# Attention scores that contract over 32 rows instead of 128 with a masked query, in an eight-core transformer decoder on Trainium2

## The chip, the cores and the metric

The kernel runs on all 8 cores of one Trainium2 chip, the same program on each, with 4 of the 32 sequences as a core's own. The time of a run is the device time, in microseconds (us), of the slowest core. Engines are called PE (TensorE: matmuls; PEld is its loading of weights), DVE (VectorE), ACT (ScalarE), POOL (GpSimd) and SP (SyncE, which here only issues DMAs). Matmuls read SBUF and write the eight banks of PSUM.

## The reference, cut to what matters

Two decoder layers over x of 32 sequences x 64 tokens x 128 features. Layer 0 has self attention, cross attention over a context, and an expert network; layer 1 has the same shape with another attention and a quantised convolution. The change lies in the first two attentions, which both have 16 heads of 8 features. Of the second, the 4 key and value heads are each shared by 4 query heads. Self attention is

```python
q, k, v = (qkv[0], qkv[1], qkv[2])
scores = jnp.einsum('bhqd,bhkd->bhqk', q, k) * scale
attn = jax.nn.softmax(scores, axis=-1)
out = jnp.einsum('bhqk,bhkd->bhqd', attn, v)
```

and cross attention computes the same form with K and V from the context. The router of the expert network takes its choice over all tokens of all sequences, so every core runs layer 0 up to the router for all 2048 tokens and only then goes on with its own 256.

## The kernel before, in words

**Items.** The 2048 tokens are 8 pairs of 128-token tiles. An item is one pair in one of the two attentions, so there are 16 items (`ITEMS`): items 0 to 7 are self attention, 8 to 15 (`second(k)`) cross attention, which also runs the output projection and the router. Each item covers 256 tokens, or 4 sequences (`PB`).

**Units.** The 16 heads of an item are 4 groups (`G`) of 4 heads (`HG`). A unit is one group: a [128, 512] tile of scores in one of three PSUM banks (`psS0`, `psS1`, `psQ`, called `scorebank`). Features sit on the 128 partitions: group g owns the 32 partitions 32g to 32g+31 (`SLOT` = 32), and each head has 8 of them. So there are 64 units.

**How scores are made.** `pipe_qk` (ACT) copies K and Q out of PSUM to `kT` and `qT`, [128, 256] each, with their biases. `pipe_masks` (POOL) then writes two expanded tiles of [128, 4 x 256]: `kx` holds K four times, each copy zero outside the 8 rows (modulo 32) of one head of a group; `qx` holds Q four times, copy g zero outside the 32 rows of group g. Both are double-buffered over items (`k % 2`). `pipe_scores` (PE) issues four matmuls per unit, one for each sequence: 64 query columns of `qx` are the weights, and the 4 x 64 columns of `kx` are the moving operand. They contract over all 128 rows, 96 of which are zero on the query side. In float32 a matmul appears in the trace as two records, so a unit is 8. Even sequences write PSUM rows 0 to 63, odd ones 64 to 127.

**The rest of a unit.** `pipe_max` and `pipe_shift` (DVE) take the row maximum and subtract it, `pipe_exp` (ACT) takes the exponential, `pipe_transpose` (PE, L1542) transposes it in four 128x128 pieces, `pipe_probsT` (ACT) copies it out, and `pipe_values` (PE, L1558) multiplies by V. `pipe_back` (L1569) transposes the sums of an item back.

**Order.** All of it is written out by hand. Step i of the loop `STEPS` runs on every engine at once through `pipe_pe`, `pipe_act`, `pipe_dve` and `pipe_pool`: PE makes scores of item i+1 while it transposes and multiplies item i, and ACT and POOL prepare item i+2. DVE interleaves the normalisation of later items (`pipe_stats`, `pipe_apply`, L297) with the maxima and shifts; its reciprocal square roots come from POOL (L290). Each engine takes its instructions in the order written. Waits are on semaphores: `t.mask` counts finished masks, `t.qk` finished copies of K and Q, `t.scores` finished units, `t.shift` finished shifts. A unit may start when the unit three before it is shifted (`wait(pe, t.shift, u - 2)`).

**The first item.** Its query mask is made by DVE, not POOL (`dve_first_mask`, L1418), and PE waits for it through `init.firstmask`.

**Around the pipe.** Before it, PE runs dummy matmuls on `ones` (`keep_clock`, L310). Behind the pipe come the experts, the causal attention of layer 1, its tempered cross attention (scores at L352, whose single-buffered `qx` and `kx` are the first halves of the same tiles) and the convolution.

Of the kernel before, what the change touches and what calls it, by code (L numbers as in the profile page):

```python
# [17 lines left out]
P = 128  # L18
# [68 lines left out]
def build(nc, x_in, ctx_in, packs_in, out):  # L87

    at, width = offsets()
    with ExitStack() as ctx:  # L90
# [53 lines left out]
        qT = sb("qT", [P, TOK])  # L144
        kT = sb("kT", [P, TOK])
        querybias = sb("querybias", [P, G])
        qx2 = sb("qx2", [P, 2, G, TOK])
        kx2 = sb("kx2", [P, 2, HG, TOK])
        qx, kx = qx2[:, 0, :, :], kx2[:, 0, :, :]
# [102 lines left out]
        init = sems("init", "half round ones values late firstmask")  # L252
# [1162 lines left out]
        def dve_first_mask(dve):  # L1415

            wait(dve, t.qk, 2)
            nc.vector.tensor_tensor(qx2[:, 0, :, :], bc(qT[:], 1, 4), bc(w("groupmask"), 2, TOK), ALU.mult).then_inc(init.firstmask.sem, 1)  # L1418

        def pipe_dve(dve, i):  # L1420
# [14 lines left out]
            if i == STEPS[0] + 1:  # L1435
                dve_first_mask(dve)
# [86 lines left out]
        def pipe_scores(pe, k, g):  # L1523

            u = G * k + g
            wait(pe, t.mask, 2 * k + 1)
            if k == 0:
                pe.wait_ge(init.firstmask.sem, init.firstmask.at(1))
            wait(pe, t.shift, u - 2)
            for b in range(PB):  # L1530
                o = 64 * (b % 2)
                last = nc.tensor.matmul(scorebank[u % 3][o:o + 64, (b // 2) * 256:(b // 2) * 256 + 256],  # L1532
                                        qx2[:, k % 2, g, b * S:(b + 1) * S], kx2[:, k % 2, :, b * S:(b + 1) * S], start=True, stop=True)
            last.then_inc(t.scores.sem, 1)
# [142 lines left out]
        def pipe_qk(act, k):  # L1677
# [3 lines left out]
            wait(act, t.mask, 2 * k - 1)  # L1681
            if k == 1:
                act.wait_ge(init.firstmask.sem, init.firstmask.at(1))
            nc.scalar.activation(kT[:], psK[:, TOK:2 * TOK], ACT.Identity, bias=w(p + "_bk")).then_inc(t.qk.sem, 1)  # L1684
            nc.scalar.activation(qT[:], psK[:, 0:TOK], ACT.Identity, bias=w(p + "_bq")).then_inc(t.qk.sem, 1)
# [90 lines left out]
        def pipe_masks(pool, k):  # L1776

            wait(pool, t.scores, G * (k - 1))
            for n, (dst, src, mask) in enumerate(((kx2, kT, "headmask"), (qx2, qT, "groupmask"))):
                wait(pool, t.qk, 2 * k + n + 1)  # L1780
                if k == 0 and n == 1:
                    pool.wait_ge(init.firstmask.sem, init.firstmask.at(1))
                    break
                nc.gpsimd.tensor_tensor(dst[:, k % 2, :, :], bc(src[:], 1, 4), bc(w(mask), 2, TOK), ALU.mult).then_inc(t.mask.sem, 1)  # L1784
# [245 lines left out]
```

## Time and profile before

| what | us |
|---|---|
| median of 3 runs (lowest, highest) | 306.31 (305.78, 306.94) |
| profiled execution: span of its slowest core, core 2 | 305.4 |
| spans of the 8 cores in it | 300.2 to 305.4 |
| PE busy in that span | 275.7 (90%) |
| DVE busy | 218.1 (71%) |
| ACT busy | 164.6 (54%) |
| POOL busy | 107.7 (35%) |

The page gives the time of the profiled execution as the span of its slowest core alone; the median of the runs lies 0.9 us above that span. Busy shares are averages over stages: the pipe of items fills the span from about 6 to 212 us, and the other stages follow.

### The profile page before, as it was taken

The numbers are of one execution on the slowest core, as the hardware profiler recorded it, in microseconds if no ns is written. First come the engines' busy times: TensorE is split into PE (matmuls) and PEld (weight loads), VectorE is DVE, ScalarE is ACT, GpSimd is POOL, SyncE is SP. The second block draws the span as 40 slices with busy tenths as digits, with TensorE's granted clock in tenths as the row PEclk, the third lists the DMA queues.
The fourth block names the chain that finished last, engine by engine and source line by source line (L and its number), as shares of the span: only waits on it lengthen the run. The fifth ranks groups of instructions, "written<-read, shape, count | busy, mean of one in ns | idle before, by whom it ended". The sixth has DMA issues, their size and how long they took to land.

```text
span 305.4 us, 7777 instructions; the slowest of 8 cores (300.2 to 305.4 us)
## 1 busy us (share of the span) xinstructions
PE 275.7 (90%) x3048; PEld 192.7 (63%) x3048; DVE 218.1 (71%) x570; ACT 164.6 (54%) x326; POOL 107.7 (35%) x105
## 2 busy tenths in 40 slices
PE   7469999999999999999999999899798985869992
PEld 4336666666667666766766767687676773548541
DVE  4678776976888898978897977776836742853534
ACT  2226657657656756756656666447704653663032
POOL 2463355255266246346256150000706201420000
PEclk9897999999999999999999999999959999895798
DMA  6998000000000000000000000000000000000000
GB/s 196 329 345 293 14 3 0 2 2 2 3 1 3 2 2 0 3 2 2 1 2 2 3 0 2 2 2 2 2 0 2 0 2 0 2 0 2 1 0 19
DMA packets 1620, 9.57 MB, mean 31 GB/s; under 512 B 176, under 2 KB 560, under 8 KB 1072
## 3 DMA queue, kind: packets, MB, share of 16 engines
q1 hardware_dynamic: 1584, 9.07, 9.1%
q8 instruction: 25, 0.41, 0.6%
q14 instruction: 11, 0.09, 0.1%
HBM read 8.94 MB, written 0.13 MB: 30 GB/s over the span
## 4 chain that ended last, share of the span: by engine, by line
PE 71%; DVE 14%; issue 7%; ACT 3%; DMA 2%; POOL 1%; POOLq 0%; SPq 0%; ACTq 0%; DVEq 0%
PE psS L1532 13%; PE psT L1542 12%; PE psT L1558 11%; PE psQ L1532 6%; PE psV L1519 4%; PE psK L1500 3%; DMA x<-x_tiles 2%; PE psO L1569 2%; PE psK L1501 2%; DVE xn L297 2%; PE psS L1013 2%; PE psS L566 1%; PE psV L917 1%; PE psK L1484 1%; PE psS L352 1%
## 5 line engine op out<-in xcount | busy, mean ns | idle before, releaser
L1699 ACT ACTIVATE probsT<-psT 128x512 f32<-128x512 f32 x64 | 38.2, 597 | 44.9 <-PE psT L1542 44.9
L1532 PE MATMUL psS<-kx,qx 128*64 128x256 f32 x344 | 47.1, 396 | 2.4 <-DVE shifted L1358 2.4
L1692 ACT ACTIVATE probs<-shifted 128x512 f32<-128x512 f32 x64 | 40.1, 627 | 13.7 <-DVE shifted L1358 13.6
L290 POOL TENSOR_TENSOR rstd<-vareps,minus_half 128x2 f32<-128x2 f32 x19 | 13.3, 700 | 91.8 <-DVE vareps L284 66.8
L1558 PEld LDWEIGHTS psT<-probsT,vwide 128*32 128x32 f32 x1024 | 30.7, 109 | 23.6 <-issue 17.9
L1350 DVE TENSOR_REDUCE rowmax<-psS 128x8 f32<-128x512 f32 x43 | 29.5, 685 | 18.8 <-PE psS L1532 18.7
L1542 PE MATMUL psT<-w_A,probs 128*128 128x128 f32 x256 | 42.4, 289 | 0.0
L1558 PE MATMUL psT<-probsT,vwide 128*32 128x64 f32 x1024 | 41.0, 222 | 1.4 <-ACT probsT L1699 1.3
L1784 POOL TENSOR_TENSOR kx<-kT,w_A 128x1024 f32<-128x1024 f32 x16 | 30.3, 1894 | 21.8 <-ACT kT L1684 21.8
L1532 PEld LDWEIGHTS psS<-kx,qx 128*64 128x64 f32 x344 | 21.2, 137 | 17.9 <-issue 8.2
L1542 PEld LDWEIGHTS psT<-w_A,probs 128*128 128x128 f32 x256 | 27.1, 141 | 6.5 <-issue 0.8
L1358 DVE TENSOR_TENSOR shifted<-psS,rowmax 128x512 f32<-128x512 f32 x43 | 29.6, 689 | 1.1
L1784 POOL TENSOR_TENSOR qx<-qT,w_A 128x1024 f32<-128x1024 f32 x15 | 28.4, 1894 | 0.0
L1532 PE MATMUL psQ<-kx,qx 128*64 128x256 f32 x168 | 22.7, 391 | 0.0
L290 POOL TENSOR_TENSOR crstd<-cvareps,minus_half 128x2 f32<-128x2 f32 x8 | 5.5, 692 | 41.1 <-DVE cvareps L284 41.1
L297 DVE TENSOR_SCALAR xn<-x,mv,rstd 128x128 f32<-128x128 f32 x38 | 15.1, 441 | 6.5 <-POOL rstd L290 6.2
L1350 DVE TENSOR_REDUCE rowmax<-psQ 128x8 f32<-128x512 f32 x21 | 14.4, 685 | 4.8 <-PE psQ L1532 4.6
L310 PE MATMUL psK<-ones 128*128 128x256 bf16 x94 | 14.6, 291 | 2.7 <-DVE esums L698 1.3
L1532 PEld LDWEIGHTS psQ<-kx,qx 128*64 128x64 f32 x168 | 10.3, 136 | 7.3 <-issue 4.0
L1358 DVE TENSOR_TENSOR shifted<-psQ,rowmax 128x512 f32<-128x512 f32 x21 | 14.5, 690 | 0.6
L1709 ACT ACTIVATE vwide<-psV 64x256 f32<-64x256 f32 x32 | 12.7, 397 | 2.4 <-PE psV L1519 1.7
L1716 ACT ACTIVATE headsum_T<-psT 128x512 f32<-128x512 f32 x16 | 9.6, 598 | 7.5 <-PE psT L1558 7.5
(306 smaller groups left out, 484.0 us busy)
## 6 DMA issues: line engine op xcount, KB each, us to landing
w_D<-weights_D SPq DMA_DIRECT2D x1, 2608.0 KB, 25.8
w_F<-weights_F SPq DMA_DIRECT2D x1, 1536.0 KB, 11.8
w_C<-weights_C SPq DMA_DIRECT2D x1, 1256.0 KB, 18.4
context<-ctx_T SPq DMA_DIRECT2D x1, 1024.0 KB, 15.0
x<-x_tiles SPq DMA_DIRECT2D x1, 896.0 KB, 7.1
w_E<-weights_E SPq DMA_DIRECT2D x1, 637.5 KB, 26.7
w_A<-weights_A SPq DMA_DIRECT2D x1, 326.0 KB, 3.5
w_B<-weights_B SPq DMA_DIRECT2D x1, 321.5 KB, 12.6
```

The source lines that it names most:

```text
L290: nc.gpsimd.tensor_tensor(b.rstd[:], b.vareps[:], minus_half[:], ALU.pow).then_inc(n.rstd.sem, 1)
L297: nc.vector.tensor_scalar(dst[:, a, :], src(a), b.mv[:, a, 0:1], b.rstd[:, a, :], ALU.subtract, ALU.mult).then_inc(n.normed.sem, 1)
L310: nc.tensor.matmul(bank[:, 0:2 * P], halves[:, 0:P], halves, start=True, stop=True)
L1350: nc.vector.tensor_reduce(rowmax[:, g, :, :].rearrange("p t h -> p (t h)"), scorebank[(G * k + g) % 3][:, :].rearrange("p (r m) -> p r m", ...
L1358: nc.vector.tensor_tensor(shifted[:, g, :].rearrange("p (r m) -> p r m", m=S), scorebank[(G * k + g) % 3][:, :].rearrange("p (r m) -> p r ...
L1532: last = nc.tensor.matmul(scorebank[u % 3][o:o + 64, (b // 2) * 256:(b // 2) * 256 + 256], qx2[:, k % 2, g, b * S:(b + 1) * S], kx2[:, k % ...
L1542: last = nc.tensor.transpose(psT[0][:, q * P:(q + 1) * P], probs[:, g, q * P:(q + 1) * P], ident)
L1558: last = nc.tensor.matmul(sumbank[o:o + SLOT, at_token:at_token + S], vwide[:, k % 2, 2 * a + b, hp, :], probsT[:, g % 2, 2 * a + q, 64 * ...
L1692: nc.scalar.activation(probs[:, g, :], shifted[:, g, :], ACT.Exp, scale=DH ** -0.5).then_inc(t.exp.sem, 1)
L1699: nc.scalar.activation(probsT[:, g % 2, :, :].rearrange("p k n -> p (k n)"), psT[0][:, :], ACT.Copy).then_inc(t.pT.sem, 1)
L1709: nc.scalar.activation(vwide[r, k % 2, :, :, VW * e:VW * e + DH], psV[r, 0:PB * 64].rearrange("p (b q d) -> p b q d", b=PB, d=DH), ACT.Cop ...
L1784: nc.gpsimd.tensor_tensor(dst[:, k % 2, :, :], bc(src[:], 1, 4), bc(w(mask), 2, TOK), ALU.mult).then_inc(t.mask.sem, 1)
```

## The change

The unit's four matmuls take only the 32 partitions of their own group from both operands (`rows`). Each then has 32 active rows instead of 128 and stands in a 32x64 tile of the array at row 32g, instead of a 128x64 tile at row 0. The query side is read straight from the copy of Q, so `qx2`, its mask on POOL (15 instructions) and the first mask on DVE go. Since PE now reads the copy of Q itself, that copy gets two buffers (`qT2`), ACT waits ahead of it until the scores of the item before last are done, and PE waits for `t.qk` as well as for `t.mask`, which now counts one mask for each item. K is masked as before. The order of units and groups stays. The later attentions keep a `qx` of one buffer, filled as before.

```diff
@@ -141,12 +141,13 @@
         xT = xT2[:, 0, :]
         context = sb("context", [P, B * S])
         cT = context[:, 0:TOK]
-        qT = sb("qT", [P, TOK])
+        qT2 = sb("qT2", [P, 2, TOK])
+        qT = qT2[:, 0, :]
         kT = sb("kT", [P, TOK])
         querybias = sb("querybias", [P, G])
-        qx2 = sb("qx2", [P, 2, G, TOK])
+        qx = sb("qx", [P, G, TOK])
         kx2 = sb("kx2", [P, 2, HG, TOK])
-        qx, kx = qx2[:, 0, :, :], kx2[:, 0, :, :]
+        kx = kx2[:, 0, :, :]
 
         vbd = sb("vbd", [P, PB, H // 2, 2, VW])
         vcontext = sb("vcontext", [P, PB, H // 2, 2, VW])
@@ -249,7 +250,7 @@
         load = sems("load", "first x context A B C D E F out")
         loads = {"A": load.A, "B": load.B, "C": load.C, "D": load.D, "E": load.E, "F": load.F}
 
-        init = sems("init", "half round ones values late firstmask")
+        init = sems("init", "half round ones values late")
         ident = w("ident")
 
         def pair(t, j):
@@ -1412,11 +1413,6 @@
                 at = VW * half + DH
                 nc.vector.memset(vwide[64 * half:64 * half + 64, :, :, :, at:at + 1], 1.0).then_inc(init.values.sem, 1)
 
-        def dve_first_mask(dve):
-
-            wait(dve, t.qk, 2)
-            nc.vector.tensor_tensor(qx2[:, 0, :, :], bc(qT[:], 1, 4), bc(w("groupmask"), 2, TOK), ALU.mult).then_inc(init.firstmask.sem, 1)
-
         def pipe_dve(dve, i):
 
             if i == PAIRS:
@@ -1432,8 +1428,6 @@
                 weights_mean_dve(dve)
             if there(i + 3):
                 pipe_apply(dve, i + 3)
-            if i == STEPS[0] + 1:
-                dve_first_mask(dve)
             if there(i + 1):
                 pipe_shift(dve, i + 1, 0)
             if routed(i - 2):
@@ -1523,14 +1517,14 @@
         def pipe_scores(pe, k, g):
 
             u = G * k + g
-            wait(pe, t.mask, 2 * k + 1)
-            if k == 0:
-                pe.wait_ge(init.firstmask.sem, init.firstmask.at(1))
+            wait(pe, t.mask, k + 1)
+            wait(pe, t.qk, 2 * k + 2)
             wait(pe, t.shift, u - 2)
+            rows = slice(SLOT * g, SLOT * g + SLOT)
             for b in range(PB):
                 o = 64 * (b % 2)
                 last = nc.tensor.matmul(scorebank[u % 3][o:o + 64, (b // 2) * 256:(b // 2) * 256 + 256],
-                                        qx2[:, k % 2, g, b * S:(b + 1) * S], kx2[:, k % 2, :, b * S:(b + 1) * S], start=True, stop=True)
+                                        qT2[rows, k % 2, b * S:(b + 1) * S], kx2[rows, k % 2, :, b * S:(b + 1) * S], start=True, stop=True)
             last.then_inc(t.scores.sem, 1)
 
         def pipe_transpose(pe, k, g):
@@ -1678,11 +1672,10 @@
 
             p = weights_of(k)
             wait(act, t.qk_ps, k + 1)
-            wait(act, t.mask, 2 * k - 1)
-            if k == 1:
-                act.wait_ge(init.firstmask.sem, init.firstmask.at(1))
+            wait(act, t.mask, k)
             nc.scalar.activation(kT[:], psK[:, TOK:2 * TOK], ACT.Identity, bias=w(p + "_bk")).then_inc(t.qk.sem, 1)
-            nc.scalar.activation(qT[:], psK[:, 0:TOK], ACT.Identity, bias=w(p + "_bq")).then_inc(t.qk.sem, 1)
+            wait(act, t.scores, G * (k - 1))
+            nc.scalar.activation(qT2[:, k % 2, :], psK[:, 0:TOK], ACT.Identity, bias=w(p + "_bq")).then_inc(t.qk.sem, 1)
 
         def pipe_exp(act, k, g):
 
@@ -1776,12 +1769,8 @@
         def pipe_masks(pool, k):
 
             wait(pool, t.scores, G * (k - 1))
-            for n, (dst, src, mask) in enumerate(((kx2, kT, "headmask"), (qx2, qT, "groupmask"))):
-                wait(pool, t.qk, 2 * k + n + 1)
-                if k == 0 and n == 1:
-                    pool.wait_ge(init.firstmask.sem, init.firstmask.at(1))
-                    break
-                nc.gpsimd.tensor_tensor(dst[:, k % 2, :, :], bc(src[:], 1, 4), bc(w(mask), 2, TOK), ALU.mult).then_inc(t.mask.sem, 1)
+            wait(pool, t.qk, 2 * k + 1)
+            nc.gpsimd.tensor_tensor(kx2[:, k % 2, :, :], bc(kT[:], 1, 4), bc(w("headmask"), 2, TOK), ALU.mult).then_inc(t.mask.sem, 1)
 
         def pipe_plusbias(pool, k):
```

On POOL at the start of the pipe, the masks (L1784) of items 0 and 1 and what stands around them; `rstd` is the reciprocal square root for a later item, `x<-x,w_A` adds a bias (L1792). Before:

```order
L290 TENSOR_TENSOR rstd<-vareps,minus_half 128x2 [waits in_normed,in_vareps]
L1784 TENSOR_TENSOR kx<-kT,w_A 128x1024 [waits pipe_qk]
L1792 TENSOR_TENSOR x<-x,w_A 128x256 [waits in_normed,init_firstmask,pipe_qk]
L290 TENSOR_TENSOR rstd<-vareps,minus_half 128x2 [waits in_normed,in_vareps]
L1784 TENSOR_TENSOR kx<-kT,w_A 128x1024 [waits pipe_qk]
L1784 TENSOR_TENSOR qx<-qT,w_A 128x1024 [waits pipe_qk]
L1792 TENSOR_TENSOR x<-x,w_A 128x256 [waits in_normed]
L290 TENSOR_TENSOR rstd<-vareps,minus_half 128x2 [waits in_normed,in_vareps]
L1784 TENSOR_TENSOR kx<-kT,w_A 128x1024 [waits pipe_qk,pipe_scores]
```

Now (in the changed file the mask of K is L1773, the bias L1781, the square root L291):

```order
L291 TENSOR_TENSOR rstd<-vareps,minus_half 128x2 [waits in_normed,in_vareps]
L1773 TENSOR_TENSOR kx<-kT,w_A 128x1024 [waits pipe_qk]
L1781 TENSOR_TENSOR x<-x,w_A 128x256 [waits in_normed]
L291 TENSOR_TENSOR rstd<-vareps,minus_half 128x2 [waits in_normed,in_vareps]
L1773 TENSOR_TENSOR kx<-kT,w_A 128x1024 [waits pipe_qk]
L1781 TENSOR_TENSOR x<-x,w_A 128x256 [waits in_normed]
L291 TENSOR_TENSOR rstd<-vareps,minus_half 128x2 [waits in_normed,in_vareps]
L1773 TENSOR_TENSOR kx<-kT,w_A 128x1024 [waits pipe_qk,pipe_scores]
```

The mask of item 1's queries, which stood between its mask of keys and the bias, is gone, and so it is in every later item; the bias of item 0 no longer waits for DVE's first mask.

On DVE at the same place: the normalisation of items 1 and 2 (`xn`), the first mask (L1418) and the first maximum and shift. Before:

```order
L297 TENSOR_SCALAR xn<-x,mv,rstd 128x128 [waits in_xT_ps,in_rstd]
L297 TENSOR_SCALAR xn<-x,mv,rstd 128x128
L1418 TENSOR_TENSOR qx<-qT,w_A 128x1024 [waits pipe_qk]
L273 BN_STATS stats<-x 128x6 x2
L276 MEMSET carrier 128x1 [waits in_stats]
L278 BN_AGGR mv<-stats 128x2 x2
L282 TENSOR_SCALAR vareps<-mv 128x2 [waits in_rstd,in_aggr]
L1350 TENSOR_REDUCE rowmax<-psS 128x8 [waits pipe_scores]
L297 TENSOR_SCALAR xn<-x,mv,rstd 128x128 [waits in_xT_ps,in_rstd]
L297 TENSOR_SCALAR xn<-x,mv,rstd 128x128
L1358 TENSOR_TENSOR shifted<-psS,rowmax 128x512 [waits pipe_rowmax]
```

Now:

```order
L298 TENSOR_SCALAR xn<-x,mv,rstd 128x128 [waits in_xT_ps,in_rstd]
L298 TENSOR_SCALAR xn<-x,mv,rstd 128x128
L274 BN_STATS stats<-x 128x6 x2
L277 MEMSET carrier 128x1 [waits in_stats]
L279 BN_AGGR mv<-stats 128x2 x2
L283 TENSOR_SCALAR vareps<-mv 128x2 [waits in_rstd,in_aggr]
L1351 TENSOR_REDUCE rowmax<-psS 128x8 [waits pipe_scores]
L298 TENSOR_SCALAR xn<-x,mv,rstd 128x128 [waits in_xT_ps,in_rstd]
L298 TENSOR_SCALAR xn<-x,mv,rstd 128x128
L1359 TENSOR_TENSOR shifted<-psS,rowmax 128x512 [waits pipe_rowmax]
```

Only the first mask is gone; all else stands in its order.

On PE the first unit and what stands ahead of it. Before:

```order
L1519 MATMUL psV<-w_A,xT 64x64 [waits init_ones,pipe_xT]
L1519 MATMUL psV<-w_A,xT 64x64 x7
L1500 MATMUL psK<-xT,w_A 128x256 [waits pipe_xT]
L1501 MATMUL psK<-xT,w_A 128x256
L1532 MATMUL psS<-kx,qx 64x256 [waits init_firstmask,pipe_mask]
L1532 MATMUL psS<-kx,qx 64x256 x3
```

Now (the score matmuls are L1526):

```order
L1513 MATMUL psV<-w_A,xT 64x64 [waits init_ones,pipe_xT]
L1513 MATMUL psV<-w_A,xT 64x64 x7
L1494 MATMUL psK<-xT,w_A 128x256 [waits pipe_xT]
L1495 MATMUL psK<-xT,w_A 128x256
L1526 MATMUL psS<-kx,qT 64x256 [waits pipe_qk,pipe_mask]
L1526 MATMUL psS<-kx,qT 64x256 x3
```

No matmul moves; the weights are read from `qT2`, and the wait for the first mask has become one for the copy of Q.

## Rows read from the trace of the kernel before

**Rows 1.** Page part 5 of core 2, costliest groups: busy us, mean ns, idle before.

```profile
L1784 POOL TENSOR_TENSOR qx<-qT,w_A 128x1024 f32<-128x1024 f32 x15 | 28.4, 1894 | 0.0
...
L1532 PEld LDWEIGHTS psQ<-kx,qx 128*64 128x64 f32 x168 | 10.3, 136 | 7.3 <-issue 4.0
```

**Rows 2.** Spans of the cores and their mean granted TensorE clock.

```profile
core 2: 305.4 us, clock 0.952
```

**Rows 3.** Stretches: busy us (instructions) of PE, PEld, DVE, ACT, POOL; clock; DMA.

```profile
97.00:108.02 11.02, 11.02 (x140) 7.41 (x142) 9.37 (x23) 7.06 (x15) 5.32 (x5) 1.00 0.01 2
25.00:187.00 162.00, 161.04 (x1990) 110.13 (x1991) 132.65 (x336) 103.20 (x206) 74.21 (x58) 1.00 0.04 12
194.60:204.20 9.60, 8.19 (x121) 6.81 (x121) 7.53 (x29) 4.83 (x9) 0.69 (x1) 1.00 0.01 2
```

**Rows 4.** Timeline of a unit in the steady state: start, us, engine, form.

```profile
96.93 1.08 PE L1532 MATMUL psS<-kx,qx 128*64 128x256 f32 x8
...
97.94 0.64 PE L1558 MATMUL psT<-probsT,vwide 128*32 128x64 f32 x16
```

**Rows 5.** Chain that ended last, around its last items: start, us, what.

```profile
187.37 0.86 PE psS L1532 x8
...
190.05 1.01 PE psQ L1532 x7
```

**Rows 6.** Timeline of the start of the pipe.

```profile
12.65 1.21 DVE L1418 TENSOR_TENSOR qx<-qT,w_A 128x1024 f32<-128x1024 f32 x1
...
17.02 1.89 POOL L1784 TENSOR_TENSOR kx<-kT,w_A 128x1024 f32<-128x1024 f32 x1 [1.49 <-ACT kT L1684]
17.50 0.69 DVE L1350 TENSOR_REDUCE rowmax<-psS 128x8 f32<-128x512 f32 x1 [2.75 <-PE psS L1532]
...
18.10 2.75 DVE L297 TENSOR_SCALAR xn<-x,mv,rstd 128x128 f32<-128x128 f32 x2
...
18.87 1.89 POOL L1784 TENSOR_TENSOR qx<-qT,w_A 128x1024 f32<-128x1024 f32 x1
20.77 0.68 DVE L1358 TENSOR_TENSOR shifted<-psS,rowmax 128x512 f32<-128x512 f32 x1
...
21.59 1.08 PE L1532 MATMUL psS<-kx,qx 128*64 128x256 f32 x8 [2.42 <-DVE shifted L1358]
...
22.98 1.83 PE L1532 MATMUL psS<-kx,qx 128*64 128x256 f32 x8
```

**Rows 7.** The same on core 0, whose clock was low there.

```profile
20.55 2.11 DVE L297 TENSOR_SCALAR xn<-x,mv,rstd 128x128 f32<-128x128 f32 x2
```

**Rows 8.** Timeline of item 9, around the router's normalisation.

```profile
154.26 2.37 DVE L297 TENSOR_SCALAR cxn<-x,cmv,crstd 128x128 f32<-128x128 f32 x2
...
158.58 0.61 PE L1586 MATMUL psV<-w_B,headsT 128*128 128x128 f32 x4
...
159.50 0.41 PE L1484 MATMUL psK<-w_A,xn 128*128 128x128 f32 x2 [0.32 <-DVE logits L1404]
```

**Rows 9.** Timeline of PE where matmuls with 8 active rows stand.

```profile
213.73 0.39 PE L842 MATMUL psQ<-selT,selmat 8*128 8x256 bf16 x2
213.96 0.38 PE L842 MATMUL psT<-selT,selmat 8*128 8x256 bf16 x2
214.26 1.08 PE L509 MATMUL psS<-w_D,biascols 128*32 128x128 f32 x32
```

**Rows 10.** The same for matmuls with all 128 rows.

```profile
267.20 0.83 PE L310 MATMUL psK<-ones 128*128 128x256 bf16 x6 [1.14 <-DVE esums L698]
267.96 0.40 PE L749 MATMUL psT<-w_E,ones 1*128 1x32 f32 x2
```

**Rows 11.** Clock on core 0 at the start, columns as in rows 3.

```profile
16.00:19.00 3.00, 3.00 (x10) 1.80 (x12) 0.17 (x1) 1.63 (x4) 1.21 (x3) 0.50 1.01 330
```

**Rows 12.** Tempered attention on core 2, columns as in rows 3.

```profile
258.50:292.40 33.90, 28.96 (x225) 20.50 (x225) 18.90 (x48) 14.43 (x28) 6.44 (x8) 0.80 0.00 1
```

**Rows 13.** The same stage on core 3.

```profile
258.00:288.50 30.50, 24.54 (x225) 16.34 (x225) 18.89 (x48) 14.51 (x29) 6.45 (x8) 0.95 0.00 1
```

## The prediction

> **What bounds the kernel now.** I read the costliest groups first. They name the suspect: POOL spends 28.4 us on 15 query masks of 1894 ns each [rows 1]. Then I asked which engine sets the pace in the pipe. In one item, 97.00 to 108.02 us, PE is busy for all 11.02 us, DVE for 9.37 and POOL for 5.32; from 25 to 187 us PE is busy for 161.04 of 162.00 us, always at a granted clock of 1.00, the 2.4 GHz level [rows 3]. So PE bounds the pipe and POOL has half of its time to spare: the 28.4 us removed there lie beside PE's work and are worth nothing in themselves. What can count is PE's time for a unit, the 0.96 us in which PE idles between 25 and 187 us, and the start of the pipe, where PE waits for DVE.
>
> **PE's score matmuls: 64 units.** A unit is 8 records; the next block starts 1.01 us after it [rows 4]. The chain of waits shows what that consists of. A unit right behind matmuls in the same 64-column tiles takes 0.86 us, one behind the 128-column transposes 1.01 us [rows 5]. So 0.86 us is streaming and 0.15 us the change of tile. The change keeps the number of matmuls and their 256 columns, and only takes rows away. The trace of before has no float32 unit of 32 rows, so I bound it. The nearest rows are four matmuls with 8 active rows, which the compiled program puts in a 32-row tile as it will the new ones: from the first to the next block, in other tiles, 0.53 us [rows 9]. Six of the same 256 columns with all 128 rows take 0.76 us by the same measure [rows 10]; they follow one another at 0.11 us, so four would take 0.54. Fewer rows bring neither a shorter stream nor a shorter change of tile beyond 0.01 us. At 0 to 0.01 us for each of 64 units that is 0 to -0.6 us; I take -0.3.
>
> The bounds are far wider. Below: the whole 0.15 us of the tile change goes in all units, 64 x 0.15 = -9.6 us. Above: weights can no longer be loaded beside a running matmul of the same rows. A load takes 136 ns [rows 1]; three of the four pairs in a unit would show it, 64 x 3 x 0.136 = +26 us. I take the value of the 8-row matmuls, which are nearest to both ends: their loads lie beside each other's matmuls, since four of them fit in 0.53 us.
>
> One change of tile is new. Before the last item's second unit the value projection stands directly ahead of the scores, in the same tiles: that is the 0.86 us unit [rows 5]. Its rows now differ, so it pays 0.15 us: +0.15.
>
> The Trainium skill has a rule here that speaks against the change: TensorEngine Tiling (Array Packing), section Key Properties, says that changing the tiling mode, not just the tile, drains the engine. The trace agrees with a drain, by the 0.15 us above. By that rule 63 of 64 units change mode before and after the edit alike, and the rule adds the same +0.15 us, so it doesn't turn the sum.
>
> **Waits.** Each unit now waits on three counts, not two. All are long met in the steady state: item k's masks and copies are made a step ahead of its scores. The matmuls of V wait on one or three counts by group, and PE's pace is the same 11.02 us an item, so I put a met wait at 0. ACT's new wait, ahead of the copy of Q, is for the scores of the item before last, which PE finished a step earlier. Queued behind it would be the exponentials; 0.
>
> **POOL and DVE together: the start.** DVE's two normalisations of item 2 start at 18.10 and take 2.75 us; POOL works on `kx` from 17.02 to 18.91 and on `qx` from 18.87 to 20.76 [rows 6]. DVE ends at 20.85, 0.09 us after POOL. The same pair elsewhere takes 2.37 us beside a mask [rows 8]. So this DVE operation stands still while POOL runs. Behind it in DVE's queue is the first shift (20.77), and for that PE idles 2.42 us until unit 3 starts at 21.59 [rows 6]. Without `qx` DVE is free after `kx`, at 18.91 + 0.09 = 19.00, or up to 0.3 us later: the shift, unit 3 and all behind it move by 1.85 to 1.55 us. On core 0, where PE ran at the low clock and the maximum came later, the pair starts at 20.55, when `kx` is over; it takes 2.11 us [rows 7] and would take some 0.6: -1.5 us. What is late next is DVE's own chain of maxima and shifts, which moves as a whole, and then PE's order. PE is gated by this chain until item 0's transposes and bound by itself from there on, so the gain stays in front of the pipe and all of it reaches the end: I take -1.5, with 0 and -2.4 (all of PE's idle time) as ends.
>
> The Trainium skill tells why: SBUF — State Buffer, section "SBUF: two separate sides", calls the port pair of VectorE and GpSimd an exclusive lock, for which the loser fully blocks. By that rule DVE would be released at the end of `kx`, at 18.91, and the gain is 1.85 rather than 1.5.
>
> The first item's mask on DVE (1.21 us at 12.65) goes too [rows 6]. DVE idles 2.75 us after it, until the first unit's scores are there at 17.50, and that unit starts behind PE's own projections, well after 13.86. So it is hidden: 0, and no less if its cover goes, since nothing takes its place.
>
> **The middle.** In item 9 the router's normalisation takes 2.37 us beside a `qx` [rows 8]. DVE then runs late up to the logits, and PE idles 0.32 us and starts its transposes of tokens 159.50 - 158.58 = 0.92 us after its previous block, which without a wait would be four matmuls at some 0.11, or 0.45. With DVE 1.7 us earlier the wait goes: -0.5. In other items DVE's lost time is covered by PE, which runs through [rows 3]: 0.
>
> **Sum.** -1.5 (start) - 0.5 (item 9) - 0.3 (units) + 0.15 (tile change) = -2.15 us. The profiled span is 305.4 us [rows 2] and would be 303.25. The median of the runs, 306.31, lies 0.9 us above that span, and I keep that distance: 304.15, say 304.2 us. The slowest core is chosen mostly by the clock in the tempered attention behind the pipe: 33.9 us at 0.80 on core 2 [rows 12] against some 30.5 us at 0.95 on core 3 [rows 13]. The change doesn't touch that stage, and with eight cores one nearly always falls in it; it adds about 0.5 us of uncertainty.
>
> **Rivals.**
>
> A. *The clock doesn't hold with 32 rows (slower).* The scores are the longest stretch of PE's stream, and three quarters of the array would rest in them. If the clock then comes back later at the start, one more item runs at 1.2 GHz. A unit at the low clock takes 1.83 us instead of 1.08 [rows 6], so +0.75 for each of four, and the transposes and projections about as much again: +6 us, 310. It decides from about three units' worth on, where it eats the 2.15 us. For it: on core 0 the clock was still 0.50 from 16 to 19 us with PE busy throughout [rows 11]. Against: from 194.60 to 204.20, with no score matmul at all and PE busy 8.19 of 9.60 us, the clock stays at 1.00 [rows 3]. The rival of the weight loads (+26 us, 330) has the 8-row matmuls against it [rows 9] and 2 in 100.
>
> B. *The change of tile gets cheaper with fewer rows.* Half of the -9.6 us: 299.5 us. For it: only a quarter of the rows needs to be emptied. Against: 0.53 and 0.54 us [rows 9, 10].
>
> C. *The start gives nothing.* DVE could be as slow beside `kx` alone, or the gain at the start falls on cores that don't end last. Then -0.5 - 0.3 + 0.15 = -0.65 is left: 305.7. Against: core 2 and core 0 both show the stall [rows 6, 7].
>
> **How the numbers follow.** About 0.5% (1.5 us) is what can be told from no change, so faster begins at 304.8 and slower at 307.8. The forecast has 0.60, with its own range 303.0 to 305.2, and four fifths of that below 304.8. B has 0.12, C 0.18, A with the loads 0.10. Faster: 0.48 + 0.12 + a little of C = 0.62. Slower: 0.10 from A. The rest, 0.28, is the same. The range of 8 in 10 leaves out A and most of the far half of B: 300.5 to 306.9.
>
> **What the profile of the changed kernel would show.** Units of 8 records at 1.00 to 1.01 us up to the next block; the value projection before the last item's second unit followed by one of 1.01 instead of 0.86. No query mask on POOL, and POOL's busy time 28 us lower. At the start, DVE's pair for item 2 ending within 0.4 us of the end of `kx`, and PE's wait for the first shift under 1 us. No idle time of PE before the transposes of tokens in item 9. An item at 11.02 us in the steady state. I'd be wrong if an item's period differs from 11.02 by more than 0.05 us, or if the clock is below 1.00 between 30 and 200 us.

## The result, and the profile after

The changed kernel's median is 313.93 us (312.48 to 315.90, 4 runs) against 306.20 us (305.78 to 306.94, 4 runs): a ratio of 1.024, with a 95% interval of 1.0193 to 1.0287. So it is slower; whether by more than 2% the interval leaves open. The ratios leave out executions that count as slow (here the one of 315.90 us); the medians hold them and alone would give 1.025. The prediction was 304.2 us with a range of 300.5 to 306.9. In its own profiled execution the slowest core spans 313.4 us, where before had 305.4 [rows 2].

The cores of the changed kernel, with their spans and mean granted clocks:

```profile
core 0: 300.7 us, clock 0.962
...
core 2: 310.3 us, clock 0.927
...
core 7: 313.4 us, clock 0.916
```

Six cores lie between 300.7 and 303.0 us, within the range of the eight before; cores 2 and 7 are 9 to 12 us longer, at a lower mean clock. In the other three executions two or three cores, never the same set, lie between 309.5 and 314.0 us, so 10 of the 32 spans in all. The metric takes the slowest core, so one of eight is enough.

The page of the changed kernel (core 7), cut to its totals, the granted clock in 40 slices of 7.8 us, and two groups of the pipe:

```profile
span 313.4 us, 7760 instructions; the slowest of 8 cores (300.7 to 313.4 us)
...
PE 281.3 (90%) x3048; PEld 193.2 (62%) x3048; DVE 206.6 (66%) x569; ACT 164.2 (52%) x326; POOL 78.3 (25%) x90
...
PEclk9575558999999999999999999999998999599996
...
L1526 PE MATMUL psS<-kx,qT 32*64 32x256 f32 x344 | 48.9, 411 | 2.4 <-DVE shifted L1359 2.4
...
L1526 PEld LDWEIGHTS psS<-kx,qT 32*64 32x64 f32 x344 | 21.0, 139 | 19.3 <-issue 13.2
```

POOL fell from 107.7 to 78.3 us, about what the masks cost (28.4 us [rows 1]). PE grew by 5.6 us, though it does no more work: the clock row reads 5 from the fourth to the sixth slice. A weight load is as long as before (139 against 136 ns [rows 1]).

Core 2 is the core whose start the prediction was worked out on. Engines' busy time there by stretch in the changed kernel (the number behind POOL's is the granted clock):

```profile
core 2: us, PE busy (x) PEld busy (x) DVE busy (x) ACT busy (x) POOL busy (x), PEclk, DMA share, GB/s
...
22.00:29.00 7.00, 7.00 (x40) 4.15 (x40) 5.42 (x15) 4.12 (x9) 0.70 (x1) 0.54 0.94 328
29.00:46.50 17.50, 17.50 (x132) 10.90 (x129) 6.75 (x16) 6.55 (x13) 3.19 (x3) 0.50 0.08 31
```

From 29.0 to 46.5 us PE is busy without a gap, at 0.50, the 1.2 GHz level, and gets through 132 matmuls. Core 0 of the same execution, in the same stretch (same columns), gets through 226 at 1.00:

```profile
29.00:46.50 17.50, 17.50 (x226) 11.54 (x222) 12.23 (x28) 10.78 (x22) 5.68 (x5) 1.00 0.07 28
```

All eight cores fall to the low clock (or still have it) at 21 to 23 us. On six it ends between 27.8 and 29.5 us, on core 2 at 46.5 and on core 7 at 49.2. In the kernel before only core 2 fell after 20 us, for 3.4 us, and core 0 still had the low clock until 20.7.

The time line of PE on core 2 in the changed kernel (start, length, line, operands, count; in brackets idle time and its releaser). The blocks of transposes (L1536) at 24.29, 43.56 and 55.83 each stand directly ahead of a projection of V, one item apart:

```profile
17.11 0.72 PE L1526 MATMUL psS<-kx,qT 32*64 32x256 f32 x4
...
18.54 0.67 PE L1526 MATMUL psQ<-kx,qT 32*64 32x256 f32 x2
21.07 1.08 PE L1526 MATMUL psS<-kx,qT 32*64 32x256 f32 x8 [1.87 <-DVE shifted L1359]
...
22.45 1.91 PE L1526 MATMUL psS<-kx,qT 32*64 32x256 f32 x8
24.29 1.12 PE L1536 MATMUL psT<-w_A,probs 128*128 128x128 f32 x4
...
43.56 1.12 PE L1536 MATMUL psT<-w_A,probs 128*128 128x128 f32 x4
...
46.57 0.60 PE L1495 MATMUL psK<-xT,w_A 128*128 128x256 f32 x2
...
55.83 0.66 PE L1536 MATMUL psT<-w_A,probs 128*128 128x128 f32 x4
```

The item from 24.29 to 43.56 takes 19.27 us. The same places in the trace of before:

```profile
24.74 1.12 PE L1542 MATMUL psT<-w_A,probs 128*128 128x128 f32 x4
...
36.12 0.66 PE L1542 MATMUL psT<-w_A,probs 128*128 128x128 f32 x4
...
47.14 0.66 PE L1542 MATMUL psT<-w_A,probs 128*128 128x128 f32 x4
```

So the changed kernel is 0.45 us ahead, then 7.44 behind, then 8.69 behind (the clock comes back 3 us into that item). At the tempered attention behind the pipe (first matmul 258.51 before, 266.47 after) it is still 7.96 us behind. The whole loss is made in one place, between 24 and 47 us. The tempered attention itself took 33.9 us before, at a clock of 0.80 [rows 12], and 31.0 after, at 0.92, so by luck the spans end only 4.9 us apart. The length of a score unit at the full clock and the semaphore waits take no part in it.

### The profile page after: what moved, and what is told of

It reads as the page before. It is cut to its first block, busy times and chain, and to the rows that moved or that the text cites. A ratio compares the mean times of both kernels' runs of the same rounds, so it can differ in the third digit from the quotient of the medians.

```text
span 313.4 us, 7760 instructions; the slowest of 8 cores (300.7 to 313.4 us)
## 1 busy us (share of the span) xinstructions
PE 281.3 (90%) x3048; PEld 193.2 (62%) x3048; DVE 206.6 (66%) x569; ACT 164.2 (52%) x326; POOL 78.3 (25%) x90
## 4 chain that ended last, share of the span: by engine, by line
PE 76%; DVE 10%; issue 5%; ACT 4%; DMA 3%; POOL 1%; POOLq 0%; SPq 0%; ACTq 0%; DVEq 0%
PE psS L1526 14%; PE psT L1536 12%; PE psT L1552 12%; PE psQ L1526 7%; PE psV L1513 4%; PE psK L1494 4%; DMA x<-x_tiles 3%; PE psK L1495 2%; PE psO L1563 2%; PE psS L1014 2%; DVE xn L298 2%; PE psS L567 1%; PE psK L1478 1%; PE psV L918 1%; PE psS L353 1%
## 5 line engine op out<-in xcount | busy, mean ns | idle before, releaser
L1526 PE MATMUL psS<-kx,qT 32*64 32x256 f32 x344 | 48.9, 411 | 2.4 <-DVE shifted L1359 2.4
L1552 PEld LDWEIGHTS psT<-probsT,vwide 128*32 128x32 f32 x1024 | 32.1, 113 | 25.1 <-issue 20.2
L1536 PE MATMUL psT<-w_A,probs 128*128 128x128 f32 x256 | 44.3, 298 | 0.0
L1552 PE MATMUL psT<-probsT,vwide 128*32 128x64 f32 x1024 | 42.7, 228 | 1.4 <-ACT probsT L1692 1.3
L291 POOL TENSOR_TENSOR rstd<-vareps,minus_half 128x2 f32<-128x2 f32 x19 | 13.3, 699 | 116.6 <-DVE vareps L285 78.0
L1773 POOL TENSOR_TENSOR kx<-kT,w_A 128x1024 f32<-128x1024 f32 x16 | 30.3, 1892 | 29.9 <-ACT kT L1676 27.8
L1526 PEld LDWEIGHTS psS<-kx,qT 32*64 32x64 f32 x344 | 21.0, 139 | 19.3 <-issue 13.2
L1536 PEld LDWEIGHTS psT<-w_A,probs 128*128 128x128 f32 x256 | 28.3, 146 | 6.8 <-issue 1.4
L1526 PE MATMUL psQ<-kx,qT 32*64 32x256 f32 x168 | 24.4, 411 | 0.0
L298 DVE TENSOR_SCALAR xn<-x,mv,rstd 128x128 f32<-128x128 f32 x38 | 13.5, 397 | 6.5 <-POOL rstd L291 6.5
L291 POOL TENSOR_TENSOR crstd<-cvareps,minus_half 128x2 f32<-128x2 f32 x8 | 5.5, 690 | 44.4 <-DVE cvareps L285 44.4
L1526 PEld LDWEIGHTS psQ<-kx,qT 32*64 32x64 f32 x168 | 10.5, 139 | 8.2 <-issue 5.4
L311 PE MATMUL psK<-ones 128*128 128x256 bf16 x94 | 13.2, 274 | 2.1 <-DVE vareps L285 0.8
L274 DVE BATCH_NORM_STATS2 stats<-x 128x6 f32<-128x128 f32 x38 | 9.1, 281 | 5.0 <-DMA x<-x_tiles 4.7
```

The source lines that it names most:

```text
L291: nc.gpsimd.tensor_tensor(b.rstd[:], b.vareps[:], minus_half[:], ALU.pow).then_inc(n.rstd.sem, 1)
L298: nc.vector.tensor_scalar(dst[:, a, :], src(a), b.mv[:, a, 0:1], b.rstd[:, a, :], ALU.subtract, ALU.mult).then_inc(n.normed.sem, 1)
L311: nc.tensor.matmul(bank[:, 0:2 * P], halves[:, 0:P], halves, start=True, stop=True)
L1536: last = nc.tensor.transpose(psT[0][:, q * P:(q + 1) * P], probs[:, g, q * P:(q + 1) * P], ident)
L1552: last = nc.tensor.matmul(sumbank[o:o + SLOT, at_token:at_token + S], vwide[:, k % 2, 2 * a + b, hp, :], probsT[:, g % 2, 2 * a + q, 64 * ...
L1773: nc.gpsimd.tensor_tensor(kx2[:, k % 2, :, :], bc(kT[:], 1, 4), bc(w("headmask"), 2, TOK), ALU.mult).then_inc(t.mask.sem, 1)
```

## The experiments

The theory after the result (R in the expectations) was: matmuls with 32 active rows do less than those with 128 to bring the clock back once it has fallen. One rival (M) was that the removed masks shift the start and leave PE idle in a bad place. The other (O) was that the units of one item, now in different row groups, overlap, finish early, and leave PE a gap that costs the clock. Later came a question within the first: what then brings the clock back on six cores (P: the work on the whole array, the projections and fill). Each batch shared its own runs of the kernel before, and the ratios are to these.

**1. Which part of the change does it?** The kernel before with nothing but the slices of rows; both masks stay:

```diff
+            rows = slice(SLOT * g, SLOT * g + SLOT)
-   qx2[:, k % 2, g, b * S:(b + 1) * S], kx2[:, k % 2, :, b * S:(b + 1) * S], ...
+   qx2[rows, k % 2, g, b * S:(b + 1) * S], kx2[rows, k % 2, :, b * S:(b + 1) * S], ...
```

> The kernel before, with only the 32-row slices in the score matmuls; the masked query is still made by POOL and DVE and waited for. Theory R (32-row score matmuls do less to bring the clock back and to hold it): some cores show 0.50 well past 29 us, and the time is 311 to 316, about 1.5 us worse than the changed kernel or equal to it, since the relief of DVE at the start is missing. Theory M (the removed masks shift the start of the pipe so that PE idles in a bad place): without that shift the time is that of before, 305.5 to 307. Theory O (units 0 to 2 now overlap across row groups, which leaves PE idle longer ahead of unit 3): the clock falls near 22 us as in the changed kernel, but nothing in it keeps it down for more than 7 us; 307 to 309.

Measured: 319.23 us, 1.0407 (1.0372 to 1.0441), worse than the 311 to 316 expected. Four of eight cores are low until 47.6 to 50.1 us. Core 4 of this kernel, the fourth unit and a stretch with columns as above:

```profile
22.92 1.54 PE L1533 MATMUL psS<-kx,qx 32*64 32x256 f32 x6 [3.41 <-DVE shifted L1358]
30.00:50.00 20.00, 20.00 (x137) 12.35 (x136) 6.75 (x16) 7.51 (x15) 5.04 (x4) 0.50 0.08 32
```

And the other part alone, the changed kernel with all rows in the scores:

```diff
-            rows = slice(SLOT * g, SLOT * g + SLOT)
+            rows = slice(0, P)
```

> The changed kernel with its scores contracted over all 128 rows of the unmasked query and of the keys (so each score sums over four heads and isn't the reference's); no query mask anywhere. Theory R: the clock behaves as in before, the start gains 1.2 to 1.5 us and item 9 0.5 us: 304 to 305. Theory M: the low stretch stays, 311 or more. Theory O: no overlap of units, so 304 to 305 as well; this run doesn't separate R from O.

Measured: 305.04 us, 0.9945 (0.9927 to 0.9963). No core has the low clock between 20 and 219 us. Core 2 of this kernel:

```profile
21.29 1.08 PE L1526 MATMUL psS<-kx,qT 128*64 128x256 f32 x8 [0.60 <-DVE shifted L1359]
30.00:50.00 20.00, 20.00 (x251) 13.57 (x250) 14.03 (x37) 13.34 (x27) 5.62 (x6) 1.00 0.05 17
```

The two parts pull apart: the edit of the rows costs 4.1%, the missing mask is worth 0.55%, about 1.7 us. They don't add up to the 2.4% of both together; two cores were caught there and four here, and how many are caught differs from one execution to the next. In the 20 us from 30 to 50 the first core does 137 matmuls and the second 251, both without a gap. The masks' removal (M) does no harm by itself.

This pair doesn't yet tell R from O, as the edit of the rows changes PE's wait ahead of the fourth unit as well. It is 3.4 to 4.0 us on the eight cores with the rows alone, 1.3 to 2.4 in the kernel before, 1.9 to 2.4 in the changed kernel and at most 0.65 here with 128 rows and no mask. So the 4.1% hold the fewer rows and a longer wait together.

**2. Does a fill ahead of the gap save it?** The kernel has a helper, `keep_clock`, that issues bf16 matmuls of 128x128 constants by 256 columns into a bank whose content is not used. Ten of them in PE's queue ahead of the fourth unit, where PE waits for DVE's first shift:

```diff
+            if i == -1:
+                keep_clock(pe, 10, psO)
```

In the changed kernel:

> The changed kernel with 10 dummy matmuls (full array, 128x256 bf16) on PE ahead of unit 3, where it waits for the first shift. If the idle time there makes the clock fall and the 32 rows only keep it down (R and O together): no core shows a low clock after 21 us, and the time is 303 to 305. If the 32-row matmuls alone pull the clock down: the low stretch stays, 310 or more.

In the kernel before:

> The kernel before with the same 10 dummy matmuls, the control. All theories: its clock fell at 23 us on one core only, for 3.4 us, so at most 1 us is to be had: 305 to 306.5.

Measured: changed kernel with fill 304.00 us, 0.9911 (0.9884 to 0.9937); before with fill 306.45 us, 0.9989 (0.9965 to 1.0013). PE on core 2 of the changed kernel with fill:

```profile
17.93 1.27 PE L311 MATMUL psO<-ones 128*128 128x256 bf16 x10
19.93 1.08 PE L1526 MATMUL psS<-kx,qT 32*64 32x256 f32 x8 [0.73 <-DVE shifted L1359]
```

The dummies take 1.27 us out of the wait, 0.73 us is left of it (0.7 to 1.2 on the eight cores), and the unit at 19.93 and the next one run at the high clock. Only core 4 has a low stretch afterwards, 3.4 us. This version is 0.9% faster than the kernel before, and the fill alone gives that kernel nothing. Against it the change is worth 0.9911 / 0.9989 = 0.992, or -2.4 us: the predicted sum, -2.15.

**3. Is it the overlap and the gap?** Item 0's units all in rows 0 to 31, so that none can lie beside another:

```diff
-            rows = slice(SLOT * g, SLOT * g + SLOT)
+            rows = slice(0, SLOT) if k == 0 else slice(SLOT * g, SLOT * g + SLOT)
```

> The changed kernel, in which the four units of item 0 all take the 32 rows of group 0 (so item 0's output isn't the reference's): no two neighbouring units lie in different rows, and none can overlap. Theory O (the overlap of units 0 to 2, which leaves PE idle for 1.9 us ahead of unit 3, is what lets the clock fall near 22 us): PE's idle time there is about 1 us or less, few cores fall, the time is 303.5 to 306. Theory R (the small number of rows is enough by itself): the clock is at 0.50 near 22 us as before and stays there on some cores, 311 to 316.

Measured: 315.27 us, 1.0302 (1.0270 to 1.0334): no better than the changed kernel's 1.024. Seven of eight cores are low until 48.2 to 50.4 us. Core 2:

```profile
15.30:49.30 34.00, 34.00 (x204) 19.69 (x202) 15.23 (x36) 12.88 (x26) 6.57 (x7) 0.50 0.47 156
```

Here PE had no gap at all in 34.00 us and the clock still stayed at 0.50. The Trainium skill, TensorE: Matmul & The Clock Gate, section "Why this matters for your kernels", advises to keep TensorE busy continuously to get the full clock. Here that was not enough, and the measurement decides.

The counterpart is experiment 7: the units of items 0 and 1 have 128 rows there and follow one another too, PE waits at most 0.3 us ahead of the fourth unit, and all eight cores are back by 20.1 us. The rival O falls as the cause of the long stretch: neither the overlap nor the idle 1.87 us is needed.

What starts the fall at 21 to 23 us is less clear. Seven cores of the changed kernel fall there with waits of 1.9 to 2.4 us, one of the kernel before with waits of 1.3 to 2.4, and none with 128 rows and at most 0.65 us. In this run the two cores that were back at 18 us fell again, with waits of 0.7 and 0.8 us, which points to the rows. But these are two cores, and the shares of rows and wait in the fall stay open.

**4. The return of the clock, measured by itself.** In the middle of the pipe, six products on POOL hold PE up before step 7. This is done in the kernel before and in the changed kernel with fill (the six products themselves are left out of the cut):

```diff
+            if i == 7:
+                pe.wait_ge(init.stall.sem, init.stall.at(6))
```

> The kernel before, with PE held up once in the steady state: six extra products on POOL (128x1024, 1.9 us each, on a scratch tile) start when unit 1 of item 7 is scored, and PE waits for them ahead of step 7. PE idles some 5 to 6 us near 105 us and the clock falls. With 128-row scores it comes back within 7 us: the low stretch from the stall on is 3 to 10 us. Time 313 to 318.

> The same hold-up of PE in the changed kernel with the 10 dummy matmuls at the start (which keep the start clean). Theory R: the low stretch after the stall is much longer than in the kernel before, 15 us and more on some cores, and the time 8 us or more above that of the stalled kernel before. If the long low stretches need something particular to the start (the loads by DMA, the first items): as short as in the kernel before, and the time 2 us below it.

PE on core 2, the kernel before with the hold-up:

```profile
111.33 0.69 PE L1484 MATMUL psK<-w_A,xn 128*128 128x128 f32 x2 [10.21 <-POOL squares L1811]
111.95 1.98 PE L1532 MATMUL psQ<-kx,qx 128*64 128x256 f32 x8
...
114.85 0.90 PE L1542 MATMUL psT<-w_A,probs 128*128 128x128 f32 x4
115.68 0.69 PE L1519 MATMUL psV<-w_B,context 128*64 128x64 f32 x16
```

The changed kernel with fill and the hold-up:

```profile
107.38 0.69 PE L1478 MATMUL psK<-w_A,xn 128*128 128x128 f32 x2 [8.24 <-POOL squares L1802]
...
110.90 1.12 PE L1536 MATMUL psT<-w_A,probs 128*128 128x128 f32 x4
111.94 1.12 PE L1513 MATMUL psV<-w_B,context 128*64 128x64 f32 x16
113.00 1.13 PE L1494 MATMUL psK<-context,w_B 128*128 128x256 f32 x2
```

The order of work is the same; the hold-up lasted 10.2 us in the first and 8.2 in the second. With 128 rows the transposes at 114.85 are the first block that is faster again, and the clock is back 4.1 us after PE resumed; over the eight cores 3.1 to 5.9 us, median 3.6. With 32 rows the same transposes (1.12) and the projection of V (1.12 instead of 0.69) are still slow; it is back 6.5 us after, over the cores 6.3 to 8.0, median 6.9, and always at the projections or in the unit right behind them. I had expected at least 15 us for 32 rows, and that missed; why 32 rows cost some 3 us here and up to 20 at the start isn't shown. Both took 320 us in all, but with hold-ups of different length and two runs each, so the totals tell nothing; the time of return does. The second kernel's two runs are 7 us apart, and the trace of the slower one shows why: core 7 fell at the start in spite of its ten dummies and stayed low.

```profile
23.70:44.00 20.30, 20.30 (x149) 12.65 (x146) 9.91 (x27) 8.82 (x18) 3.89 (x4) 0.50 0.37 128
```

**5. Is it graded in the rows?** Units of 64 rows in the changed kernel:

```diff
-            rows = slice(SLOT * g, SLOT * g + SLOT)
+            rows = slice(64 * (g // 2), 64 * (g // 2) + 64)
```

> The changed kernel with the scores contracted over 64 rows, those of two groups (so each score sums two heads and isn't the reference's). Theory R: between 32 and 128 rows; low stretches after 21 us are at most 7 us long, 304.5 to 309. If any row tile of less than 128 rows is treated alike: as the changed kernel, 312 to 316.

Measured: 311.23 us, 1.0148 (1.0061 to 1.0234), between 305.04 with 128 rows and 313.93 with 32, and above the 304.5 to 309 expected. Its interval overlaps that of the changed kernel; but spans above 309 us are 2 of 32 here and 10 of 32 there. Core 2 is low until 48.5 us, five cores until 28.9 to 31.0, and two have no second fall. Core 2, which was to be low for 7 us at most:

```profile
22.00:48.40 26.40, 26.40 (x172) 15.64 (x168) 11.80 (x30) 10.78 (x21) 3.89 (x4) 0.50 0.35 121
```

**6. Do dummies in the middle of the low item bring it back?** The changed kernel without the fill at the start, ten dummies ahead of the third unit of item 1:

```diff
+            if i == 0:
+                keep_clock(pe, 10, psO)
```

> The changed kernel, nothing at the start, but 10 dummy matmuls (full array, 128x256 bf16) in the middle of step 0, ahead of unit 2 of item 1, at about 32 to 36 us. Theory P (with 32-row scores the clock comes back only where PE runs full-array work, which an item has once, in its projections; who misses those of step 0 stays low until those of step 1, at 46 to 50 us): no low stretch from the start reaches 42 us, those that would have gone to 46 to 50 end near the dummies, and the time is 307 to 310. If the long stretches end for a reason of their own: they still end at 46 to 50 us, and the time is 314 or more, since the dummies cost 1 to 2 us.

Measured: 311.05 us, 1.0128 (1.0062 to 1.0193). The time is 1 us above the 307 to 310 expected. Cores 0 and 6 came back at 34.7 and 34.8 us, in the middle of their dummies (33.78 to 35.40 us on core 0), a place where no core of the changed kernel comes back. Core 4 did not:

```profile
32.20 2.34 PE L311 MATMUL psO<-ones 128*128 128x256 bf16 x10
34.47 1.97 PE L1526 MATMUL psS<-kx,qT 32*64 32x256 f32 x8
```

The dummies ran there at the low clock (2.34 us) and the unit behind them as well; it stayed low until 49.9 us. Two returns of three lie in the dummies, so work on the whole array seems to help, but ten dummies are not sure to be enough. Theory P is half borne out.

**7. Where are 128 rows needed?** The query mask is gone, but items 0 and 1 keep all rows in the scores and only later items take 32:

```diff
-            rows = slice(SLOT * g, SLOT * g + SLOT)
+            rows = slice(0, P) if k < 2 else slice(SLOT * g, SLOT * g + SLOT)
```

> The changed kernel with the unmasked contraction over 128 rows in items 0 and 1 alone (their output isn't the reference's) and 32 rows from item 2 on. Theory R with P: the harm is all in the first two items, where the clock has to come back; later the clock is held by 32 rows as well. 304 to 305.5, as with 128 rows everywhere (305.04), less 0.3 for 56 units at 5 ns. If 32 rows let the clock fall in the steady state too: 308 or more.

Measured: 304.39 us, 0.9913 (0.9890 to 0.9936). No core is low between 20.1 and 218 us. Core 4:

```profile
30.00:50.00 20.00, 20.00 (x252) 13.52 (x251) 14.07 (x37) 13.43 (x27) 5.66 (x6) 1.00 0.08 31
60.00:190.00 130.00, 130.00 (x1622) 88.88 (x1618) 101.50 (x279) 82.05 (x166) 37.19 (x35) 1.00 0.01 2
```

So 32 rows hold a clock that is up: 130 us of 130 at 1.00, with about 12 items of 32-row scores. The whole loss comes from the rows in the first two items, where the clock has to come back.

**8. Is more fill safer?** Sixteen dummies instead of ten at the start of the changed kernel:

```diff
-                keep_clock(pe, 10, psO)
+                keep_clock(pe, 16, psO)
```

> The changed kernel with 16 dummy matmuls ahead of unit 3 instead of 10, to see whether more of them make the start safer. With 10 one core of eight still fell at 23.7 us for 3.4 us. 16 take 1.75 us at the full clock, about the idle time of 1.9 us: 303 to 304.5 if they fit, 304.5 to 306 if PE then comes late to unit 3 on cores whose clock is low.

Measured: 304.45 us, 0.9907 (0.9857 to 0.9956), 6 runs of 301.93 to 313.03. No faster than ten. In the run of 313.03 us two cores have spans of 308.1 and 311.2 us; it has no trace, but that is the pattern of the loss. With ten dummies core 7 in experiment 4 had it too. Fill makes the loss rarer (2 of 12 executions with ten or sixteen dummies, 4 of 4 of the changed kernel without) and doesn't exclude it.

## Why the prediction was wrong, step by step

**The step that failed is the setting aside of rival A**, "the clock doesn't hold with 32 rows": it got a chance of 0.10, and the sum has no term for the clock, so it put at nothing what cost core 2 some 9 us (from 0.45 us ahead to 8.69 behind). Its mechanism was named as it happened, "the clock then comes back later at the start, one more item runs at 1.2 GHz", but I argued against it with the wrong row. That the clock stays at 1.00 from 194.60 to 204.20 without any score matmul [rows 3] shows that a clock that is up stayed up there. Experiment 7 confirms that, and it says nothing about the return. The row that bore on the return was my own "for": core 0 at 0.50 from 16 to 19 us with PE busy throughout [rows 11], and that with 128 rows. PE waits 2.42 us at the start, ahead of the fourth unit [rows 6], so a fall there was at hand in the profile of before, and core 2 had one. With eight cores and a metric of the slowest, a chance of 10 in 32 for a core would be one of 0.95 for the kernel (1 - 0.69^8, an estimate that takes the cores as independent); four of four executions had the loss.

**The size of A** was 6 us; one item took 19.27 us against 11.00 in the steady state, 8.3 us, and the next one some 1.2 us more on core 2. I had priced the other matmuls of an item "about as much again"; at half the clock PE, which is busy all the time, simply takes nearly twice as long.

**The score unit: right.** I took -0.3 us over all units, 5 ns each. The steady state of core 2 in the changed kernel:

```profile
89.59 0.66 PE L1536 MATMUL psT<-w_A,probs 128*128 128x128 f32 x4
...
91.85 1.08 PE L1526 MATMUL psS<-kx,qT 32*64 32x256 f32 x8
92.86 0.64 PE L1552 MATMUL psT<-probsT,vwide 128*32 128x64 f32 x16
...
100.59 0.66 PE L1536 MATMUL psT<-w_A,probs 128*128 128x128 f32 x4
...
156.90 0.66 PE L1536 MATMUL psT<-w_A,probs 128*128 128x128 f32 x4
...
166.99 0.61 PE L1580 MATMUL psV<-w_B,headsT 128*128 128x128 f32 x4
167.43 0.38 PE L1478 MATMUL psK<-w_A,xn 128*128 128x128 f32 x2
...
169.33 0.66 PE L1536 MATMUL psT<-w_A,probs 128*128 128x128 f32 x4
...
194.55 0.69 PE L1513 MATMUL psV<-w_B,context 128*64 128x64 f32 x16
195.16 1.08 PE L1526 MATMUL psS<-kx,qT 32*64 32x256 f32 x8
196.17 0.64 PE L1552 MATMUL psT<-probsT,vwide 128*32 128x64 f32 x16
```

A unit takes 1.01 us up to the next block (91.85 to 92.86), an item 11.00 us (89.59 to 100.59) where it was 11.02 [rows 3]: -0.02 for each of some 13 items, -0.26 in all, at the limit of what the rows resolve. Neither the loads of the weights (+26 us) nor a cheaper change of tile (rival B, 299.5 us) came. The new change of tile is there, too: from the start of V (194.55) to the block behind the last item's second unit (196.17) it is 1.62 us, where the trace of before has 1.47 (186.69 to 188.16), +0.15 as predicted.

**Item 9: right.** PE doesn't idle before the transposes of tokens at 167.43, which start 0.44 us after their predecessor instead of 0.92. From the transposes at 156.90 to those at 169.33 it is 12.43 us; from 148.48 to 161.43 in the trace of before it was 12.95. That is the -0.5.

**The start: DVE's part right, the overlap of the units missed.** DVE and POOL on core 2 of the changed kernel:

```profile
19.13 0.69 DVE L1351 TENSOR_REDUCE rowmax<-psS 128x8 f32<-128x512 f32 x1 [4.87 <-PE psS L1526]
19.73 0.59 DVE L298 TENSOR_SCALAR xn<-x,mv,rstd 128x128 f32<-128x128 f32 x2
20.25 0.68 DVE L1359 TENSOR_TENSOR shifted<-psS,rowmax 128x512 f32<-128x512 f32 x1
```

The normalisation of item 2 takes 0.59 us; with the mask of the queries beside it, it took 2.75 [rows 6]. On core 7, where POOL is still at `kx` when the pair starts, the first of the two ends 0.09 us after `kx`, as forecast. But PE's wait became 1.87 us here and 1.9 to 2.4 over the cores, where I had said it would be under 1 us. Two things ate most of the gain. The first unit started later on this core (17.11, and 16.36 in the trace of before), at the low clock. And the first three units, now in different row groups, run side by side, which the prediction didn't reckon with: the last matmuls of all three end between 19.07 and 19.21 us, so the first unit's scores come with the third's and DVE's first maximum moved from 17.50 [rows 6] to 19.13, while PE has nothing left to do from 19.21 on. With 128 rows and no mask, where they follow one another, the wait is at most 0.65 us, as forecast. The fourth unit moved from 21.59 [rows 6] to 21.07 us, by 0.5 and not by 1.5. Where the clock is good, the gain comes: without the mask and with 128 rows the kernel is 1.7 us faster, 0.3 less than the -1.5 and -0.5 predicted for the start and item 9 together; with fill the whole change is worth 2.4 us. Rival C, that the start gives nothing, is refuted by the same runs.

**Waits: right.** The third wait of a unit cost nothing that shows, since the item's period only fell.

Of the two conditions named for being wrong, the item's period in the steady state kept to 11.02, and the clock between 30 and 200 us did not keep to 1.00.

## What to carry to other kernels

Fewer active rows in a matmul leave its time as it is, but they cost the return of TensorE's clock after a fall, so look in the profile for every place where the clock could fall, and ask what runs right behind it; a stretch at full clock only shows that it is held. Keep the first items after a wait on all rows, or lay dummies on the whole array into the wait, and take the narrow matmuls from then on: the change with ten dummies gave 0.991 of the time before, the change alone 1.024. Neither is finished: the dummies leave a rare loss, and items 0 and 1 on all rows have been run only without the query's mask, so with wrong scores. With eight cores and a metric of the slowest, judge a hazard by the chance that any one core meets it.

## What the runs showed of the hardware

- The return of the clock depends on the rows of the matmuls that run, and PE busy without a gap is not enough for it (34.00 of 34.00 us at 0.50, experiment 3). After a hold-up of 8 to 10 us, it took 3.1 to 5.9 us with score units of 128 rows and 6.3 to 8.0 with 32. At the start some cores had the low clock until 50 us with 32 rows and 48.5 with 64, and none past 27 us with 128 rows. Why one core of the same execution comes back at 28 us and another at 46 to 50 stays open; in the changed kernel the ends lie at the projections of an item or in the unit right behind, one item apart, and experiment 6 shows a core that ran through ten dummies and stayed low.
- Units in different row groups overlap. The first three units of item 0, 24 matmuls, lie between 17.11 and 19.2 us on core 2, about 2.1 us at the low clock, where one unit by itself takes 1.84 (22.45 to 24.29). On core 7, at the high clock, they take 1.2 us (18.36 to 19.57), where one takes 1.01. The Trainium skill, TensorE: Matmul & The Clock Gate, says in section "Part 3: Packing small matmuls — row/col tiling" that tiles of the array can run several matmuls at once, and in section "Why this matters for your kernels" that a single matmul with 32 rows takes as long as one with 128. The trace agrees with both, by the 2.1 us and by the 1.01 us of a unit in the steady state. It gave nothing here, as elsewhere a unit stands alone between blocks of the whole array, and at the start PE waits for DVE.
